# Turned rows banked by half of the tokens, and the second turn moved behind one more down product

### Which function is being tuned?

```python
def _L0_ffn_ref(x, gate_w, up_w, down_w, gate_scale, up_scale, down_scale):
    # _quantized_matmul: weights rounded to fp8, product in fp32, times scale
    gate = jax.nn.silu(_quantized_matmul(x, gate_w, gate_scale))
    up = _quantized_matmul(x, up_w, up_scale)
    fuse = gate * up
    return _quantized_matmul(fuse, down_w, down_scale)

x = x + _L0_attn_a_ref(_layernorm(x), ...)
x = x + _L0_ffn_ref(_layernorm(x), ...)
x = x + _L0_attn_b_ref(_layernorm(x), ...)
x = x + _L0_ffn_ref(_layernorm(x), ...)
```

### What does the change do?

Before, the two banks of turned rows hold one chunk of 128 channels each, for all 512 tokens, and both are copied after the second turn. After, each bank holds both chunks of channels for 256 tokens, and each is copied (ScalarE) and subtracted (VectorE) for itself. The copy of the first half is put on ScalarE behind `head(n, 4)`. Ahead of passes 1 and 2 TensorE's second turn moves behind the down product of tile 4, and ScalarE's `head(n, 5)` moves ahead of the last normalisations; ahead of pass 3 both keep their old place.

```diff
 # ScalarE
-            def copy_h(n):
-                for c in range(C):
-                    act.wait_ge(h_turned, C * n + c + 1)
-                    act.activation(h_head[:, c, :], psum[:, BANK_H[c], :], ACT.Copy).then_inc(h_head_ready, 1)
+            def copy_h(n, half):
+                act.wait_ge(h_turned, 2 * n + half + 1)
+                act.activation(h_head[:, :, HALVES[half]], psum[:, BANK_H[half], :].rearrange("p (c s) -> p c s", c=C),
+                               ACT.Copy).then_inc(h_head_ready, 1)
...
-            copy_h(0)
+            copy_h(0, 0)
+            copy_h(0, 1)
...
                 if n >= 1:
-                    copy_h(n)
+                    copy_h(n, 1)
...
                 gate(n, 5)
                 head(n, 4)
+                if n < 3:
+                    copy_h(n + 1, 0)
+                if n != 2:
+                    head(n, 5)
                 if n in (1, 2):
                     normalise(3, tiles[2], x3)
                     normalise(3, tiles[3], x3)
-                head(n, 5)
+                if n == 2:
+                    head(n, 5)
 # VectorE
-            def h_tails(n):
-                for c in range(C):
-                    dve.wait_ge(h_head_ready, C * n + c + 1)
-                    dve.tensor_tensor(h_tail[:, c, :], psum[:, BANK_H[c], :], h_head[:, c, :],
-                                      ALU.subtract).then_inc(h_tail_ready, 1)
+            def h_tails(n, half):
+                dve.wait_ge(h_head_ready, 2 * n + half + 1)
+                dve.tensor_tensor(h_tail[:, :, HALVES[half]], psum[:, BANK_H[half], :].rearrange("p (c s) -> p c s", c=C),
+                                  h_head[:, :, HALVES[half]], ALU.subtract).then_inc(h_tail_ready, 1)
...
                 if n >= 1:
-                    h_tails(n)
+                    h_tails(n, 1)
...
                     fuse(n, 5)
+                    h_tails(n + 1, 0)
                     tail(n, 5)
...
                 if n == 0:
+                    h_tails(1, 0)
                     mark_beyond()
 # TensorE, turn_h
                 if not first:
-                    pe.wait_ge(h_tail_ready, n * C)
+                    pe.wait_ge(h_tail_ready, 2 * (n - 1) + half + 1)
                 for c in range(C):
                     for t in (2 * half, 2 * half + 1):
-                        last = pe.transpose(column(BANK_H[c], t * P, P), h_rows[:, t, c * P:c * P + P], ident[:])
-                    if half == 1:
-                        last.then_inc(h_turned, 1)
+                        last = pe.transpose(column(BANK_H[half], c * S // 2 + t % 2 * P, P), h_rows[:, t, c * P:c * P + P], ident[:])
+                last.then_inc(h_turned, 1)
 # TensorE, gate_up
-                            if m == 0 and w is gate16:
-                                pe.wait_ge(ready, n * C + (c + 1))
+                            if m == 0 and w is gate16 and c == 0:
+                                pe.wait_ge(ready, 2 * n + 2)
 # TensorE, change of pass
                 turn_h(n + 1, 0)
                 down(n, M - 3)
+                if n < 2:
+                    down(n, M - 2)
                 turn_h(n + 1, 1)
-                down(n, M - 2)
+                if n == 2:
+                    down(n, M - 2)
                 down(n, M - 1)
```

More of the change, by code:

```diff
@@ L908, in _ @@
             attention_out(K - 2)
-            h_tails(0)
+            h_tails(0, 0)
+            h_tails(0, 1)
             attention_out(K - 1)
```

### Where does the old version spend its time?

The page is one execution under the profiler, slowest core; times in us unless marked ns, Lnnn a source line. Parts: engine busy times, 40 slices in busy tenths (PEclk is TensorE's granted clock), DMA queues, the critical chain, the costliest instruction groups (busy, mean ns, idle before and its releaser), DMA issues.

```text
span 125.6 us, 2089 instructions
## 1 busy us (share of the span) xinstructions
PE 116.5 (93%) x666; PEld 77.3 (62%) x666; DVE 94.4 (75%) x226; ACT 77.6 (62%) x147; POOL 86.8 (69%) x168
## 2 busy tenths in 40 slices
PE   5997999999999999999999999989999869999970
PEld 5885468658668758745769545567446457556640
DVE  0398999919865866949797899947899946784592
ACT  2145079695875468858865278865578764579800
POOL 2246469999999888888433578889978870038831
PEclk9999999999999999999999999999999999999999
DMA  3998940000000000000000000000000000000404
GB/s 90 297 277 322 354 135 8 0 0 0 0 0 0 5 5 0 0 0 0 0 0 5 0 0 0 0 3 5 0 0 0 3 0 0 5 0 24 143 0 167
DMA packets 5682, 5.80 MB, mean 46 GB/s; under 512 B 1140, under 2 KB 5160, under 8 KB 5672
## 3 DMA queue, kind: packets, MB, share of 16 engines
q1 hardware_dynamic: 4648, 5.52, 13.3%
q10 hardware_dynamic: 960, 0.15, 0.7%
q0 software_dynamic: 64, 0.02, 0.1%
HBM read 4.63 MB, written 1.05 MB: 45 GB/s over the span
## 4 chain that ended last, share of the span: by engine, by line
PE 66%; DVE 11%; POOL 10%; ACT 4%; issue 3%; DMA 3%; SPq 0%; POOLq 0%; DVEq 0%; ACTq 0%
PE psum L1195 22%; PE psum L1211 10%; PE psum L1134 7%; PE psum L1109 7%; PE psum L1074 6%; POOL rstd L296 4%; DMA qkv_sb<-in_qkv 3%; PE psum L1067 3%; DVE stats L696 3%; PE psum L1156 2%; PE psum L1122 2%; POOL f_tail L451 2%; ACT h_rows L559 2%; ACT normed L529 2%; PE psum L1050 2%
## 5 line engine op out<-in xcount | busy, mean ns | idle before, releaser
L607 ACT ACTIVATE gated<-psum,scales 128x512 f32<-128x512 f32 x24 | 16.3, 681 | 13.1 <-PE psum L1195 13.1
L451 POOL TENSOR_TENSOR f_tail<-fused,f_head 128x512 f16<-128x512 f32 x12 | 14.1, 1173 | 12.8 <-ACT f_head L613 12.5
L1211 PE MATMUL psum<-down,f_head 128*128 128x256 bf16 x96 | 22.1, 273 | 0.5 <-POOL f_tail L451 0.5
L1211 PE MATMUL psum<-down,f_tail 128*128 128x256 bf16 x96 | 22.0, 272 | 0.0
L958 DVE SCALAR_TENSOR_TENSOR fused<-psum,up_scales_fit,gated 128x512 f32<-128x512 f32 (+1 forms) x25 | 17.8, 716 | 4.6 <-PE psum L1195 3.3
L613 ACT ACTIVATE f_head<-fused 128x512 f16<-128x512 f32 (+1 forms) x25 | 15.1, 606 | 3.4 <-DVE fused L958 3.2
L966 DVE TENSOR_TENSOR f_tail<-fused,f_head 128x512 f16<-128x512 f32 (+1 forms) x13 | 9.7, 749 | 9.2 <-ACT f_head L613 9.1
L1195 PE MATMUL psum<-h_head,up 128*128 128x512 f16 x48 | 14.3, 379 | 0.0
L1195 PE MATMUL psum<-h_tail,up 128*128 128x512 f16 x48 | 14.3, 379 | 0.0
L1195 PE MATMUL psum<-h_tail,gate 128*128 128x512 f16 x48 | 14.3, 379 | 0.0
L1195 PE MATMUL psum<-h_head,gate 128*128 128x512 f16 x48 | 14.3, 379 | 0.0
(11 more groups left out here) (167 smaller groups left out, 257.2 us busy)
## 6 DMA issues: line engine op xcount, KB each, us to landing
x_in<-in_x SPq DMA_DIRECT2D x4, 256.0 KB, 4.2
qkv_sb<-in_qkv SPq DMA_DIRECT2D x3, 256.0 KB, 4.0
gate_raw<-in_gate_w SPq DMA_DIRECT2D x1, 768.0 KB, 6.8
up_raw<-in_up_w SPq DMA_DIRECT2D x1, 768.0 KB, 8.6
down_raw<-in_down_w SPq DMA_DIRECT2D x1, 768.0 KB, 10.3
out<-x_in SPq DMA_DIRECT2D x3, 256.0 KB, 2.1
wo_sb<-in_o_proj SPq DMA_DIRECT2D x1, 256.0 KB, 5.3
down_scale_all<-in_down_scale SPq DMA_DIRECT2D x1, 128.0 KB, 10.1
```

Of the source, the lines that this page charges most:

```text
L451: pool.tensor_tensor(f_tail[:, m, :], fused[:, m % FUSED, :], f_head[:, m, :], ALU.subtract).then_inc(f_tail_by_pool, 1)
L607: act.activation(gated[:, m % 2, :], psum[:, BANK_GATE[m % 2], :], ACT.Silu, scale=gate_scales[:, m:m + 1]).then_inc(gated_ready, 1)
L1211: last = pe.matmul(down_columns(n, t), part[:, m, t * P:t * P + P], down16[:, m, :], start=(m == 0 and (t % 2 == 0 or n == 2 * B - 1) and ...
```

### What were the times without the change?

| quantity | value |
|---|---|
| median of three runs | 127.19 us |
| the profiled execution's own time | 127.35 us |
| span of the profiled execution | 125.6 us |
| TensorE matmul, busy share of the span | 93% |
| VectorE, busy share | 75% |
| GpSimd, busy share | 69% |
| ScalarE, busy share | 62% |
| share of TensorE in the chain that ended last | 66% |
| VectorE and GpSimd in that chain | 11% and 10% |

### What was expected?

It took TensorE to be on the chain at the changes of pass, where the start of the next pass's first products counts. 127.19 + 0.4 + 0.25 - 0.1 gave about 127.75 us, 8 times in 10 between 127.1 and 128.2.

### Faster or slower?

Change in run time: +0.55%.

The changed kernel takes 127.85 us, against 127.17 us for the kernel before in the same rounds. The ratio is 1.0055, with a 95% interval of 1.0043 to 1.0068: it is slower by about 0.7 us. One of the 13 executions of the changed kernel took 244.79 us, counts as slow and is left out of the ratio; what held it up is not shown. The profiled executions took 127.92 and 127.35 us by their own times, and their spans are 126.1 and 125.6 us.

What follows compares the result with a forecast made beforehand.

Steps and rivals of the forecast that it cites:

- The first change: Change into pass 1: only one down product left to hide the half's copy and subtraction; 0.4 us lost, carried on.
- The second change: Change into pass 2: moved down product waits for GpSimd's f_tail, TensorE's idle stays, one product covers; about 0.25 us lost.
- The third change: Change into pass 3: order kept, two down products behind the turn, half the copying left; nothing counted.
- The first bank of pass 0: Start of pass 0: the first bank can be copied a little earlier, a gain of up to 0.1 us.
- The strongest way to a faster kernel: Second change: GpSimd's f_tail ends clearly before the rows, down product fills the idle, 0.87 us won; 126.7 us. Faster: 0.16.
- The sum: Whole kernel: the time before plus the losses at two changes, less the gain at pass 0; about 127.75 us.

### Why was the prediction right?

The main cause of the slower time: with TensorE's second turn moved behind the down product of tile 4, only one down product (0.87 us) is left between it and the next pass. ScalarE's copy of the half just turned (0.60 us) fits beside that product. VectorE's subtraction (0.69 us) follows it and has only the next pass's first two products beside it, which read `h_head` alone and last 0.43 us. So the products that read `h_tail` start 0.70 and 0.71 us behind the `h_head` products at the two changes of pass, instead of 0.43. VectorE's first multiplication comes 0.29 and 0.22 us later, and the chain carries both on. Shortening only the two late subtractions from 0.69 to 0.42 us brought the kernel from 127.85 to 127.38 us. Putting the order of TensorE and ScalarE back, with the new banks kept, brought it to 127.26 us, a ratio of 0.9998 to the kernel before.

ScalarE's own new order does not hold up the late copies: ScalarE stood idle for 1.07 and 1.09 us before them, until the turn was done. It does push back the rows of the second change, and with TensorE's order alone put back that cost 0.48 us there (127.74 us).

Point by point:

- *The first change loses 0.4 us, since one down product can't cover copy and subtraction.* The mechanism was right and the size was too large: 0.29 us. The step that missed is the time at which the second half of `h_tail` would be there, said to be near 70.5 because VectorE has small work on the maximum in between. That work ended at 69.52, while VectorE still waited for the copy, which ended at 69.62. So it was not in the path, and the subtraction ended at 70.34. The copy and the subtraction were a little undersized: 0.55 and 0.65 are halves of pairs whose two instructions overlap, and singly they took 0.60 and 0.69 us.
- *The second change loses 0.25 us and gains nothing, since the moved product needs an `f_tail` that GpSimd finishes only when the rows come.* Right in cause and size, 0.22 us, though no terms were given for the 0.25. TensorE was idle for 0.82 us, before it was 0.83 us, and what ended the wait was GpSimd. When VectorE made this `f_tail` instead, the moved product started at 84.17 instead of 85.31, 0.33 us came back in this stretch, and the kernel took 127.36 us. The wait for the subtraction is as long as at the first change (0.28 us against 0.27); the loss is smaller because the first products of the pass come 0.06 us sooner after the rows' statistics (4.41 us instead of 4.47 behind the start of GpSimd's power).
- *The third change counts nothing.* Right: from the first multiplication of pass 2 to the last turn ahead of pass 3 it is 14.06 us in both kernels, and from the turn to the next gate product 2.24 us in both (103.29 to 105.53, and 103.85 to 106.09).
- *The first bank of pass 0 is copied earlier, which gives up to 0.1 us.* This did not come. The copy starts earlier (50.09 instead of 50.53), but VectorE reaches the subtractions at 51.43 instead of 51.45, since it has other work ahead of them. The first products with `h_tail` start at 52.74 instead of 52.71: with the new banks they need both subtractions, which end at 52.68, where before the first of the two was enough.
- *The strongest way to a faster kernel: GpSimd finishes early, because ScalarE's copy and moved head push back the rows.* The rows were pushed back, by about 0.5 us: they start at 84.67, where GpSimd's values for them were ready at 84.15. With TensorE's turn put back and ScalarE's order kept, this delay reached the chain and the kernel took 127.74 us. But GpSimd did not finish early: its `f_tail` ended at 85.26, and the rows were done at 85.75. The moved product started 0.05 us behind that `f_tail`, and the gain did not come.
- *The sum, 127.75 us.* The measured median is 127.85 us. The traces place 0.56 us of the 0.7 us between the medians (the third turn at 103.85 instead of 103.29). These 0.56 us are 0.29 and 0.22 at the two changes, and 0.04 by which the first turn starts later; the rest is rounding. The prediction's terms add up to 0.55: the 0.4 that was too large and the 0.1 that did not come cancel, so that the sum is nearer than its terms, which is luck. Where the last 0.1 us lies is not shown; the first turns of single executions of all the kernels here start between 65.90 and 66.44, so that a single pair of traces can't place it.

### What carries over to other kernels?

Before work is moved ahead of a step, count what is left behind it: a transposition that other engines still copy and split needs as much independent work after it as these take. Count it step by step: here the copy of 0.60 us had a product of 0.87 beside it, but the subtraction of 0.69 us had only the 0.43 us of the products that could do without it. And ask whether the work moved into an idle stretch can start there: its own last input came at the same moment as what the engine had been waiting for (84.92 and 84.94 in the kernel before). When the orders of two engines are changed together, run each of them alone: with the new banks and only ScalarE's order changed the kernel took 127.74 us, with the old banks and only TensorE's order changed 129.19 us, and with the new banks and both orders in the old places 127.26 us. Putting TensorE's order back alone did not recover the time: ScalarE's new order makes the rows of the second change late, which costs nothing while a product on TensorE covers them and 0.48 us when none does.

### What did the hardware show that I had not expected?

In the kernel before with only TensorE's order changed (129.19 us), two adds of VectorE in pass 2, 128x256 with both inputs in SBUF, took 1.75 us instead of 0.76: the first took 0.45 us and the second 1.38, where each takes 0.42 in the kernel before. This 1.0 us is more than the waits for `h_tail` in that kernel, 0.45 and 0.38 us. The pair started 0.01 us behind a small operation of GpSimd instead of 0.03 us ahead of it. Where the add came first, it was GpSimd's 128x2 operation that took 0.45 us instead of 0.19. The first of the two seems to hold off the other until it ends; no run here moved them apart to show it. The Trainium skill, page "SBUF — State Buffer", section "Who interferes with whom", states that a VectorE instruction with two SBUF inputs contends with a GpSimd instruction that reads SBUF, and that the order of issue decides who blocks. By that rule, the trace agrees: the second add, next to start while GpSimd's `f_tail` ran, ended at 97.44, 0.27 us behind the end of `f_tail` (97.17). That is less than the 0.42 us of a whole add, so the trace does not show that nothing of the add ran beside `f_tail`.

VectorE's late subtraction took 0.69 us for 512 columns and 0.42 us for 256. From these two, an estimate: 0.27 us for 256 columns, and 0.15 us that an instruction costs however short it is. The Trainium skill, page "Perfetto Trace Analysis", section "Optimizing Scalar/DVE Operations", gives about 125 ns of overhead per instruction for VectorE on PSUM as engine-busy time, and says that profiled latency is about twice this. The durations here are profiled ones, and their 0.15 us is nearer to the first figure than to the second.
